# A second operation, times 1.0, in every tensor_scalar of GpSimd that had one

**Profile.** The page is one execution under the profiler, slowest core; times in us unless marked ns, Lnnn a source line. Parts: engine busy times, 40 slices in busy tenths (PEclk is TensorE's granted clock), DMA queues, the critical chain, the costliest instruction groups (busy, mean ns, idle before and its releaser), DMA issues.

```text
span 221.0 us, 7861 instructions; the slowest of 8 cores (219.0 to 221.0 us)
## 1 busy us (share of the span) xinstructions
PE 197.7 (89%) x2890; PEld 163.3 (74%) x2890; DVE 167.0 (76%) x864; ACT 149.8 (68%) x484; POOL 117.1 (53%) x267
## 2 busy tenths in 40 slices
PE   8396696798987999999999899999999999999870
PEld 8193554565774786886979688898978989899760
DVE  1389997899896899899997688775458659774354
ACT  2132265779969899998877887998977999311112
POOL 0192990629999897963668741478407330110003
PEclk9979799999997999999999999999999999999998
DMA  7999950000000000000000000000000000000002
GB/s 176 302 321 342 343 181 0 3 10 0 3 6 7 3 6 10 16 0 0 7 7 9 0 7 12 10 0 9 9 3 4 13 3 3 6 0 3 3 4 95
DMA packets 3957, 10.72 MB, mean 49 GB/s; under 512 B 848, under 2 KB 1872, under 8 KB 3664
## 3 DMA queue, kind: packets, MB, share of 16 engines
q1 hardware_dynamic: 3776, 9.97, 14.1%
q10 hardware_dynamic: 144, 0.26, 0.3%
HBM read 9.18 MB, written 0.52 MB: 44 GB/s over the span
## 4 chain that ended last, share of the span: by engine, by line
PE 58%; POOL 21%; ACT 7%; DMA 5%; issue 4%; DVE 3%; SPq 0%; POOLq 0%; DVEq 0%
PE stage L1510 24%; POOL y L362 6%; POOL haar_lo L360 5%; PE scores L1692 5%; PE stage L1589 4%; PE stage L1704 4%; PE scores L1667 4%; DMA map_raw<-maps_in_d 4%; POOL yh L410 3%; POOL rstd L423 2%; PE stage L1597 2%; PE stage L1722 2%; PE stage L1526 2%; PE small L1510 2%; PE small L1624 2%
## 5 line engine op out<-in xcount | busy, mean ns | idle before, releaser
L1028 DVE CUSTOM_DVE_ANT_1 dot_junk<-yh,wmap 128x128 f32<-128x128 f32 (+1 forms) x144 | 44.4, 366 | 0.6 <-issue 0.4
L410 POOL TENSOR_SCALAR yh<-yh,band_s 128x64 f32<-128x64 f32 (+2 forms) x48 | 32.1, 684 | 0.0
L1158 DVE CUSTOM_DVE_ANT_0 scores<-scores,const 128x128 f32<-128x128 f32 x64 | 21.2, 382 | 9.2 <-PE scores L1692 9.2
L660 ACT ACTIVATE probs<-scores,neg_max 128x128 f32<-128x128 f32 x64 | 26.9, 442 | 1.6 <-DVE neg_max L1158 1.5
L668 ACT ACTIVATE probs<-probs,row_inv_sum 128x128 f32<-128x128 f32 (+1 forms) x60 | 24.4, 476 | 0.0
L421 POOL TENSOR_SCALAR var<-var 128x2 f32<-128x2 f32 x16 | 4.3, 269 | 34.6 <-ACT square_junk L642 34.4
L1510 PE MATMUL stage<-xt_hi,wh_hi 128*128 128x256 f32 x64 | 21.3, 333 | 1.1 <-DVE xt_lo L1177 0.8
L1510 PE MATMUL stage<-wh_hi,xt_hi 128*128 128x256 f32 x64 | 19.8, 309 | 0.5 <-ACT v L629 0.5
L1526 PE MATMUL stage<-y,const 128*128 128x512 f32 x32 | 17.9, 643 | 1.5 <-DVE y L362 1.2
L633 ACT COPY probs_t<-stage 128x384 f32<-128x384 f32 x32 | 15.4, 493 | 4.8 <-PE stage L1704 4.8
L1510 PE MATMUL stage<-xt_hi,wh_lo 128*128 128x256 f32 x64 | 18.2, 284 | 0.0
(11 more groups left out here) (175 smaller groups left out, 684.5 us busy)
## 6 DMA issues: line engine op xcount, KB each, us to landing
xin<-x_in_d SPq DMA_DIRECT2D x7, 512.0 KB, 19.1
w_rest<-rest_in_d SPq DMA_DIRECT2D x1, 1280.0 KB, 18.1
w_ffn<-ffn_in_d SPq DMA_DIRECT2D x1, 1024.0 KB, 22.6
map_raw<-maps_in_d SPq DMA_DIRECT2D x1, 768.0 KB, 9.1
qkv_raw<-qkv_in_d SPq DMA_DIRECT2D x1, 768.0 KB, 14.5
own<-xs SPq DMA_DIRECT2D x32, 16.1 KB, 1.8
xin<-x_in_d SPq DMA_DIRECT2D x2, 256.0 KB, 7.0
const<-second_in_d SPq DMA_DIRECT2D x1, 448.0 KB, 10.7
```

The costliest lines, as they stand in the source:

```text
L410: last = pool.tensor_scalar(yh[:, at, :, first:end], yh[:, at, :, first:end], band_s[:, n, b:b + 1], None, ALU.mult)
L660: act.activation(probs[:, n % 2, m, first:end], scores[:, m, first:end], ACT.Exp, scale=-1.0, bias=neg_max[:, j:j + 1], accum_out=row_sum[ ...
L1028: dve.tensor_tensor_reduce(junk, yh[:, at, :, first:end], weights, 1.0, 0.0, ALU.mult, ALU.add, level_dots[:, n, 0:1] if col == 9 else dot ...
L1158: last = dve.tensor_tensor_reduce(at, at, causal[:, first:end], 1.0, HIGHEST, ALU.add, ALU.min, neg_max[:, 2 * m + part:2 * m + part + 1])
```

**Timings so far.**

- time, median of 3: 223.06 us (222.88 to 223.6)
- profiled execution, span of its slowest core: 221.0 us (cores: 219.0 to 221.0)
- TensorE (PE) busy: 197.7 us, 89%
- VectorE (DVE) busy: 167.0 us, 76%
- ScalarE (ACT) busy: 149.8 us, 68%
- GpSimd (POOL) busy: 117.1 us, 53%
- chain that ended last: PE 58%, POOL 21%, ACT 7%, DMA 5%, issue 4%, DVE 3%

**Computes.**

```python
# tokens: 3-level Haar transform, each band scaled by a weight that comes from the whole image, inverse transform
cur, h, v, d = _dwt2(cur)                       # three times
aw = sigmoid(cur.reshape(B, -1) @ Wa + ba)
w = softmax(stack([h, v, d]).reshape(B, -1) @ Wd + bd)
rec = _idwt2(rec, h * w[:, 0], v * w[:, 1], d * w[:, 2])
# attention, causal, 16 heads, on the layer norm (x - m) / sqrt(v + eps)
h = h + attn(layernorm(h), Wq, Wk, Wv, Wo)
# recurrence over the axis of images, then the output gate
h = h + ffn(layernorm(h), wf, uf, bf, wi, ui, bi, wc, uc, bc, wo, uo, bo, in_c)
```

**Patch.** Three calls of GpSimd's tensor_scalar with one operation get a second one, a multiplication by the constant 1.0. The values that are written are the same. The call that already had two operations, in the last step of a core's own rows (L471), is untouched. Nothing moves.

```diff
@@ scale_bands, 4 instructions for each of images 4 to 15
-                    last = pool.tensor_scalar(yh[:, at, :, first:end], yh[:, at, :, first:end], band_s[:, n, b:b + 1], None,
-                                              ALU.mult)
+                    last = pool.tensor_scalar(yh[:, at, :, first:end], yh[:, at, :, first:end], band_s[:, n, b:b + 1], 1.0,
+                                              ALU.mult, ALU.mult)
@@ reciprocal_std, 16 instructions
-                pool.tensor_scalar(var[:, at], var[:, at], EPS, None, ALU.add).then_inc(eps_added, 1)
+                pool.tensor_scalar(var[:, at], var[:, at], EPS, 1.0, ALU.add, ALU.mult).then_inc(eps_added, 1)
@@ own_features, 10 instructions
-                    pool.tensor_scalar(low, low, ROOT_HALF, None, ALU.mult).then_inc(own_step, 1)
+                    pool.tensor_scalar(low, low, ROOT_HALF, 1.0, ALU.mult, ALU.mult).then_inc(own_step, 1)
```

**Outcome.** Faster: a run takes 1.0% less time than it did.

The kernel with the change takes 220.89 us (median of 7 runs, 220.47 to 222.74); the kernel before took 223.06 us in its 7 runs (222.57 to 224.45). The ratio is 0.9896, 95% interval 0.985 to 0.9941: faster by about 1%, 2.2 us.

What follows compares the result with a forecast made beforehand. The prediction took GpSimd to bound the kernel between 48 and 66 us, with TensorE nearly always busy from 80 us on. Its terms 1.5 + 0.5 + 0.4 = 2.4 us gave 220.7 us, range 217.8 to 223.2.

Steps and rivals of the forecast that it cites:

- The direction: GpSimd's band scalings: two operations quicker than one, 1.4 us for an image in place of 2.4; faster by over 0.3%: 0.74.
- The first term: Scaling of one image, 3.30 us at 52 us on the path to the end, should lose 1.5 us.
- The second term: A second scaling on the chain, near 110 us where TensorE is full, counts for half a microsecond at most.
- The third term: After the gap at 65 us, a shorter low-clock stretch saves 0.4 us.
- The epsilon adds: Adds of 269 ns on two columns, mostly fixed cost, change by under 0.1 us; three follow on the path.
- The sum: Whole kernel: 1.5 + 0.5 + 0.4 = 2.4 us saved, or 220.7 us.
- The other side: Second pass on GpSimd: each scaling grows by a third, 1.1 us at 52 us and near 110; 225 us; slower 0.11.

Runs made afterwards that it cites:

- four forms: Band scalings of the kernel before take turns by image: one operation, second operation times 1.0, plus 0.0, or maximum with a huge negative constant; 225.93 us, one execution.

**Why the prediction was right, and which of its terms were off.**

**The direction: right.** It argued that the second operation makes each instruction quicker, because the one call that already multiplied twice took 0.49 us on 128x256 while a single multiplication took 0.53 us on half the columns. The change made the widest band scaling fall from 1021 to 584 ns on average and the four scalings of an undisturbed image from 2.3 to 2.4 us to between 1.4 and 1.6 us (1.4 was expected); GpSimd shed 12.9 us (12 expected).

**The main cause.** Two band scalings, those of images 4 and 10, stand on the chain that sets the end. With the second operation in these two alone the kernel took 221.51 us against 224.11 us, ratio 0.989, the same as with all 74 instructions changed (0.9896). With it in the other ten images alone GpSimd was 9.6 us less busy and the ratio was 0.999 (0.9956 to 1.0023). By the mean span of all eight cores, which depends less on one core's low clock, the two images are worth 1.6 us, the ten others nothing, and the scalings of own rows with the epsilon adds 0.5 us. Most of GpSimd's gain therefore lies off the path.

**The first term, 1.5 us at image 4: over-sized.** The scaling itself shrank from 3.31 to 2.14 us, 1.17 in place of 1.5, and only 0.7 us of that reached the next reciprocal root (GpSimd's power of -0.5, which ScalarE's scaling to `xs` waits for). There GpSimd came to wait 0.41 us for ScalarE's squares. The prediction took the whole saving for path without asking when the next input would be there.

**The shortfall in size.** It took 1.4 us for an image, from undisturbed rows, and expected the scaling of image 4, 3.30 us long, to fall to 1.8; in the same ratio it would have been 1.9, and it took 2.14 us. The saving was not spread over the four instructions. Before (first two rows below) the two wide ones took 0.94 and 1.03 us and the two narrow ones 1.40 us together; after (last two rows) the wide ones took 0.48 and 0.37 us and the narrow ones still 1.36 us. Undisturbed narrow ones took 0.44 us each with one operation and 0.31 us with two. The rows give the shortest, median and longest ns and the first and last start:

```profile
L410 POOL TENSOR_SCALAR yh<-yh,band_s x2: 936/984/1033, 50.8 to 51.7; 128x256 f32<-128x256 f32 x1, 128x128 f32<-128x128 f32 x1
L410 POOL TENSOR_SCALAR yh<-yh,band_s x2: 690/702/713, 52.7 to 53.4; 128x64 f32<-128x64 f32 x2
...
L410 POOL TENSOR_SCALAR yh<-yh,band_s x2: 371/427/483, 51.0 to 51.5; 128x256 f32<-128x256 f32 x1, 128x128 f32<-128x128 f32 x1
L410 POOL TENSOR_SCALAR yh<-yh,band_s x2: 617/681/745, 51.8 to 52.5; 128x64 f32<-128x64 f32 x2
```

VectorE's dot products, which read two tiles each, began at 51.61 us before and 51.67 us after on the cores that these rows are from (core 3 before, core 4 after). What GpSimd did ahead of them took its undisturbed time, and what started beside them was stretched, in both forms. The Trainium skill, page GPSIMD Engine Reference, section Key points, says that GpSimd shares its SBUF interfaces with VectorE and contends with VectorE instructions that have two SBUF inputs; the traces fit this, with 0.69 to 0.71 us for a narrow instruction in place of 0.44, and 0.62 to 0.75 in place of 0.31. No run took the dot products away, so this cause is argued from the times of starting and not tested.

**The second term, 0.5 us at most near 110 us: under-sized.** It was discounted because TensorE shows as full there. Between the reciprocal roots of images 9 and 10 the distance fell from 12.4 to 11.4 us, and all of it is still there at the end: from image 2 to the last root of the second norm the distance fell by 1.8 us, from 147.4 to 145.6. With images 4 and 10 alone changed, the distance between the roots of images 9 and 10 fell by 0.9 us. The scaling holds back the copies that the transfer of own rows waits for, and the transfer holds back the next root. A TensorE that looks full in every slice was still led by that chain. The sum had no term for the own rows: with them and the adds alone changed, the same distance fell by 0.5 us. The two gains do not add up in full, as both together gave 1.0 in the median of the cores.

**The third term, 0.4 us for the clock: not shown.** Before, the granted clock fell to 0.83 (part of the time at 1.2 GHz, the rest at 2.4) from 65 to 75 us on two cores of eight, with TensorE busy for 3 to 4 of the 5 us from 65 on; after, on one. On the affected cores the distance between the roots of images 4 and 5 was 10.1 to 10.3 us, elsewhere 9.4 to 9.5. That is a matter of which core is hit, and no saving of the change was shown in it. Over all executions that the ratios rest on, the mean granted clock of the cores was 0.978 before, 0.982 after, 0.984 with images 4 and 10 alone changed and 0.980 in the two kernels that leave these images as they were; a small saving of this kind is possible, and its size was not separated.

**The epsilon adds: right.** They fell by 19 ns each (269 to 250), and with adds and own rows changed alone the distance from image 2 to 3 did not fall (7.1 us against 7.0).

**The sum: right by two errors that cancel.** 1.5 + 0.5 + 0.4 = 2.4 us was forecast; on the path 0.7 + 1.0 and 0.1 in small steps, 1.8 us, can be seen; the timed difference is 2.2 us with an interval of 1.3 to 3.3. That the total came so close to the forecast is luck: the first term was twice what was measured and the second half of it.

**The other side, a second pass that costs time: refuted** for multiply with multiply or add. For multiply with maximum it is what happens: 2.89 us for an image against 2.38.

**What to carry to other kernels.**

Compare the rows of the same engine's instructions per column and per form: a call with two operations that is quicker than one with a single operation is a reason to write the single one as multiply, multiply by 1.0 (or add 0.0), but not with just any second operation. Price such a gain only where the chain runs through the instruction, ask there when the next operand arrives, and follow a chain through transfers and small copies even when TensorE looks full: 8 instructions of 74 were worth 1.6 us of a mean span of 220, 40 others nothing, the remaining 26 0.5 us.

**What the runs showed of the hardware that was not expected.**

- GpSimd's tensor_scalar with a single multiplication grows by (917 - 438) / 192 = 2.5 ns per column, multiplied twice by (473 - 311) / 192 = 0.84 ns per column. Both are read from one image each whose four instructions were nearly undisturbed, 64 columns being the shortest and 256 the longest. The means over all images, 517 and 1021 ns single, 432 and 584 ns with the second operation, also hold the stretched ones. In the kernel with four forms the shortest instruction of any width took 437 ns with one operation, 312 ns with times 1.0, 311 ns with plus 0.0 and 494 ns with a maximum. Why the single form is slow was not tried beyond these four.

The rows it rests on, image 15 of the kernel before and image 12 of the kernel after, core 1 of each:

```profile
L410 POOL TENSOR_SCALAR yh<-yh,band_s x4: 438/519/917, 152.5 to 154.4; 128x64 f32<-128x64 f32 x2, 128x256 f32<-128x256 f32 x1, 128x128 f32<-128x128 f32 x1
...
L410 POOL TENSOR_SCALAR yh<-yh,band_s x4: 311/340/473, 119.3 to 120.4; 128x64 f32<-128x64 f32 x2, 128x256 f32<-128x256 f32 x1, 128x128 f32<-128x128 f32 x1
```

- The Trainium skill, page GPSIMD Engine Reference, section "Elementwise — side-by-side cycle accounting", has bodies of up to two operations per element bound by the ports at 1.03 cycles; an estimate from that page's 1.2 GHz is 0.86 ns per column for either form. The form with two operations, 0.84 ns, agrees. The single one, 2.5 ns, is three times as slow, and there the measurement decides.
- A VectorE instruction other than the dot products goes with the longest case of another GpSimd instruction: a 128x64 subtraction of the Haar step took 0.28 us at its quickest and 0.82 us once on every core of the kernel after. On core 4 it started together with a VectorE instruction on 128x512 that reads two tiles:

```profile
61.94 0.82 POOL L362 TENSOR_TENSOR y<-haar_lo 128x64 f32<-128x64 f32 x1
61.92 0.68 DVE L1202 SCALAR_TENSOR_TENSOR u_left<-w_rest,u_parts 128x512 f32<-128x512 f32 x1
```

- The clock drop after the gap near 65 us came on 2, 1, 0, 1, 4 and 3 of the 8 cores in the six profiled executions (before, after, images 4 and 10 alone, the ten other images, own rows and adds, four forms), behind much the same gap in TensorE's work. The busy time does not tell the cores apart: between 60 and 70 us TensorE was busy for 8.10 us both on a core that fell (core 1 of the kernel before) and on one that kept 1.00 (core 0 with the ten other images changed).
